# Router logits computed chunk by chunk in the tail of the half before, and read at the head of the next

## The chip, the cores and the metric

One NeuronCore of a Trainium2 chip runs the kernel as one program. The metric is the device time of one execution in microseconds; lower is better. Engines are named PE (TensorE, the matrix engine), ACT (ScalarE), DVE (VectorE), POOL (GpSimd) and SP (SyncE, which here only issues DMAs). PEld is PE's loading of weights.

## The reference

Four layers run over 2048 tokens (2 batches of 1024) of width 256, each of the form x = x + ffn(cond(x)). All is float32. The change touches three routers of layers 2 and 3:

```
L2 cond: s = sigmoid([x, cond] @ W_router.T); top 2 of 8 by s + bias; gates = s / sum   (router "t2", not changed)
L2 ffn:  p = softmax(x @ gate_W.T); top 2 of 8; + shared SwiGLU                         (router "r2")
L3 cond: s = sigmoid([x, cond] @ router_W); top 2 of 8; + shared SwiGLU, GELU experts   (router "t3")
L3 ffn:  p = softmax(x @ Wg); top 1 of 16, at most 160 tokens per expert, GELU experts  (router "r3")
```

A router's logits are a product of all 2048 tokens' features (256 of them) with a matrix of 256 by 8 or 16. For t3 the second half of the router's input is the condition vector, which gives one shift per batch.

## The kernel before, in words

Each layer is two functions, a "cond" half and an "ffn" half: `half_cond(2)`, `half_ffn2`, `half_cond(3)`, `half_ffn3`, in this order. Each half is one block: every engine has its own program in it, written out by hand, and all engines meet at a barrier at its end before any starts on the next. Between layer 2 and layer 3 stands a further pair of barriers, in which semaphores are cleared. Within a block the engines wait for one another by semaphores alone, and each runs its program in the order written.

Tokens are kept in two forms: with tokens on partitions (`xtok`, `ctok`), and "features", with the 256 features on partitions in two lots of 128 (`fx`, `fc`), which PE needs to multiply by them. Tokens come in four chunks of 512.

**The head of a half.** PE computes the router's logits (`Route.pe_logits`, L1406): `logits_in_quadrants` (L336 to L342) runs over two lots of features and four chunks; chunk g writes rows 32g to 32g+31 of PSUM bank 6, so that each chunk has a column quadrant of the PE array. In float32 each product is two passes of PE in the trace. ACT copies the bank to `quads` (`act_quads`, L1409; for t3 a sigmoid with the shift as bias, L1476), PE turns the quads back to tokens on partitions (`pe_turn`, L1413), and DVE picks experts (`picks_of`) and works out where each token goes (`places`). Beside this, ACT and DVE split the features of a chunk and the six pieces of the shared expert's weights into a high and a low part (`features_high`, `weights_high` on ACT; `features_low`, `weights_low` on DVE), for the products of the shared SwiGLU (`Glu`), which PE does as three reduced-precision passes each. PE's first such product (`up_part`) waits for four pieces. In ACT's program the order is: features, four pieces of weights, quads, two pieces. In DVE's it is: features, four pieces, `picks_of`, `places`, and then the work of the shared expert. `half_ffn3` has no shared expert: its head is the router alone.

**The tail of a half.** The last jobs of the shared expert add up a chunk's result, DVE mixes in the routed experts' results, and PE turns each finished chunk to features: `turn_result` (L466 to L474) does eight transposes into banks 6 and 7, and ACT copies the two banks into the feature buffer (`copy_result`, L476 to L479). A turn waits until the chunk before has been copied (`featured`). In `half_cond(2)` and `half_ffn2` there are eight jobs, of which 4 to 7 finish the chunks 0 to 3; the turns of 4 and 5 lie among the shared expert's products, those of 6 and 7 come last (`closing` at L1726, L1859). In `half_cond(3)` chunk 3 finishes with the last job, and chunks 0, 1 and 2 (`early`) follow as DVE mixes them (`mix`). Banks 0 to 5 hold the products of the shared expert; bank 5 is not used after the last of them is multiplied.

Of the kernel before, what the change touches and what calls it, by code (L numbers as in the profile page):

```python
# [51 lines left out]
def build(nc, a, out):  # L52
    ctx = ExitStack()
    with ctx:
# [31 lines left out]
        ident = sb("ident", [P, P])  # L86
        ones = sb("ones", [P, P])
        iota_e = sb("iota_e", [P, E0])
        condT = sb("condT", [P, KD, B])
# [246 lines left out]
        def logits_in_quadrants(pe, feat, wr, bank):  # L336
# [5 lines left out]
            return last  # L342

        def turn_quadrants(pe, quads, bank):

            for q in range(TPC):
                last = pe.transpose(psum[:, bank, q * P:(q + 1) * P], quads[:, q * P:(q + 1) * P], ident[:])
            return last
# [34 lines left out]
        class Glu:  # L383
# [82 lines left out]
            def turn_result(self, pe, tok, c, count):  # L466

                if count:
                    pe.wait_ge(self.featured, 2 * count)
                for k in range(KD):  # L470
                    for q in range(TPC):
                        last = pe.transpose(psum[:, 6 + k, q * P:(q + 1) * P], tok[:, c * TPC + q, k * P:(k + 1) * P], ident[:])
                    last.then_inc(self.turned, 1)
                self.await_featured = 2 * (count + 1)  # L474

            def copy_result(self, act, feat, c, count):  # L476
# [912 lines left out]
        class Route:  # L1389


            def __init__(self, tag, on, feat, wr, E, picks):

                self.feat, self.wr, self.E, self.picks = feat, wr, E, picks
                self.quads = sb(tag + "_quads", [P, CH], on=on)
                self.onehots = sb(tag + "_oh", [P, E, picks * NT], on=on)
                self.hots = [self.onehots[:, :, n * NT:(n + 1) * NT].rearrange("p e i -> p i e") for n in range(picks)]
                self.L = sb(tag + "_L", [P, NT, E], on=on)
                self.work = sb(tag + "_work", [P, picks * NT * E], on=on)
                self.tmp = self.work[:, 0:NT * E].rearrange("p (i e) -> p i e", e=E)  # L1400
                self.top = sb(tag + "_top", [P, picks, NT], on=on)
                self.small = sb(tag + "_small", [P, NT], on=on)
                self.done, self.copied, self.turned, self.asked, self.answered = (
                    sem(f"{tag}_{n}") for n in ("done", "copied", "turned", "asked", "answered"))

            def pe_logits(self, pe):  # L1406
                logits_in_quadrants(pe, self.feat, self.wr, 6).then_inc(self.done, 1)

            def act_quads(self, act):  # L1409
                act.wait_ge(self.done, 1)  # L1410
                act.copy(self.quads[:], psum[:, 6, :]).then_inc(self.copied, 1)

# [40 lines left out]
        class SigmoidRoute(Route):  # L1453


            def __init__(self, tag, on, feat, wr, bias, E):

                super().__init__(tag, on, feat, wr, E, 2)
                self.bias = bias
                self.s = sb(tag + "_s", [P, NT, E], on=on)  # L1460
                self.shift = sb(tag + "_shift", [P, 1], on=on)
                self.gates = sb(tag + "_gates", [P, 2, NT], on=on)
                self.shifted, self.shift_c = sem(tag + "_shifted"), sem(tag + "_shift_c")
# [12 lines left out]
            def act_quads(self, act):  # L1476
                act.wait_ge(self.shift_c, 1)
                act.wait_ge(self.done, 1)
                act.activation(self.quads[:], psum[:, 6, :], ACT.Sigmoid, bias=self.shift[:, 0:1]).then_inc(self.copied, 1)

# [171 lines left out]

        def half_cond(n, wr, bias, units, jobs, split, experts_w, scale, after):


            with ExitStack() as own:
# [15 lines left out]

                route = SigmoidRoute(f"t{n}", own, fx, wr, bias, E2)
                places = Slots(f"p{n}", own, route, runs2[:], SLOT_TILES2, big[:, EXTRA:EXTRA + NT * D],
# [7 lines left out]
                with nc.Block() as block:  # L1682
# [26 lines left out]
                    def _(pe):  # L1709
# [12 lines left out]
                        def turn(j):  # L1722
                            pe.wait_ge(glu.added, 2 * N if j >= N - 2 else 2 * (j + 1))
                            glu.turn_result(pe, ctok, jobs[j][1], j - split)
                        glu.pe_jobs(pe, split, N, between=turn)
                        for j in closing:  # L1726
                            turn(j)
                        for c in early:
                            pe.wait_ge(mixed, N - split + c + 1)
                            glu.turn_result(pe, ctok, c, N - split + c)  # L1730

                    @block.scalar
                    def _(act):
                        glu.features_high(act, 0)
                        for q in range(4):
                            glu.weights_high(act, 0, q)
                        route.act_quads(act)
                        for q in range(4, 6):
                            glu.weights_high(act, 0, q)
                        glu.act_jobs(act, 0, split)  # L1740
                        experts.act_tiles(act, lambda j: glu.weights_high(act, 1, j) if two and j < 6 else None)

                        def copy(j):
                            glu.copy_result(act, fc, jobs[j][1], j - split)
                        glu.act_jobs(act, split, N, between=copy)
                        for j in closing:
                            copy(j)
                        for c in early:
                            glu.copy_result(act, fc, c, N - split + c)
# [44 lines left out]
        def half_ffn2():  # L1794


            with ExitStack() as own:
# [10 lines left out]

                route = SoftmaxRoute("r2", own, fc, wr2, E2, 2)
                places = Slots("s2", own, route, runs2[:], SLOT_TILES2, big[:, EXTRA:EXTRA + NT * D],  # L1810
# [9 lines left out]
                with nc.Block() as block:  # L1820
# [23 lines left out]
                    def _(pe):  # L1844
# [13 lines left out]
                        glu.pe_jobs(pe, split, N, between=turn)  # L1858
                        turn(N - 2)  # L1859
                        turn(N - 1)  # L1860

                    @block.scalar
                    def _(act):
                        glu.features_high(act, 0)
                        for q in range(4):
                            glu.weights_high(act, 0, q)
                        route.act_quads(act)
                        for q in range(4, 6):
                            glu.weights_high(act, 0, q)
# [935 lines left out]
        def layer2():  # L2805
            half_cond(2, wr2c, bias2, ("g2a", "g2b"), [(u, c) for u in range(2) for c in range(NCH)], NCH,
                      a["l2c_routed"], 0.125, "h2a")
            half_ffn2()


        def half_ffn3():
# [11 lines left out]
            with ExitStack() as own:  # L2823
                route = SoftmaxRoute("r3", own, fc, wr3, E, 1)
                places = Slots("s3", own, route, runs0[:, 0:E, :], rounds, big[:, EXTRA:EXTRA + NT * D], None, LANES)
# [387 lines left out]
        def layer3():  # L3213
            half_cond(3, wr3c, bias3, ("g3",), [(0, c) for c in range(NCH)], 3, a["l3c_routed"], 1.0 / 3.0, None)
            half_ffn3()
# [70 lines left out]
```

## Time and profile before

| | |
|---|---|
| time, median of 3 runs | 1571.78 us (1570.13 to 1575.46) |
| profiled execution, its own time | 1574.17 us |
| its span, first to last instruction | 1572.5 us |
| PE / DVE / ACT / POOL busy, share of the span | 87% / 62% / 47% / 26% |
| mean granted clock of PE | 0.938 of full speed |

The span covers the whole program; the three places that the change touches lie near 642, 1211 and 1399 us of it. PE's busy share is an average over stages, and the ends of matmuls are modelled, so what a stage is worth is read from the stage itself: which wait ends last there.

### The profile page before, as it was taken

How to read it: one execution, taken by the hardware profiler on the slowest of the kernel's cores; microseconds unless marked ns; L12 is line 12 of the kernel's file. 1: busy time of each engine (PE TensorE's matmuls, PEld its weight loads, DVE VectorE, ACT ScalarE, POOL GpSimd, SP SyncE). 2: the span in 40 equal slices, each digit the busy share in tenths (PEclk: the TensorE clock that was granted, in tenths of full speed). 3: DMA queues.
4: the chain of work that ended last, by engine and by line, in shares of the span. 5: the costliest groups of instructions: out<-in, count | busy, mean ns of one | idle time of the engine just before them, and what ended most of it. 6: DMA issues, size and time to landing. Idle time of an engine off the chain costs nothing. (4 is left out here: it accounts for less than half of the span.)

```text
span 1572.5 us, 26959 instructions
## 1 busy us (share of the span) xinstructions
PE 1367.5 (87%) x8941; PEld 1033.9 (66%) x8941; DVE 982.7 (62%) x1712; ACT 732.2 (47%) x1066; POOL 415.6 (26%) x348
## 2 busy tenths in 40 slices
PE   7988879764798999798999999999897889956994
PEld 4753333532588988577888888888786679832442
DVE  5766767424754455655777777777465744367876
ACT  3366768212333333333655555555333223326993
POOL 0702222000262420020233333333100444404321
PEclk9999999855899999999999999999999999967997
DMA  4448983452322350150212220220131233353653
GB/s 165 139 161 325 368 326 112 174 181 94 134 88 94 132 185 1 54 227 1 94 37 98 108 107 28 108 107 22 49 113 51 107 117 130 112 181 122 201 173 121
DMA packets 84239, 202.40 MB, mean 129 GB/s; under 512 B 10721, under 2 KB 57698, under 8 KB 77954
## 3 DMA queue, kind: packets, MB, share of 16 engines
q1 hardware_dynamic: 69312, 160.21, 28.8%
q0 software_dynamic: 14784, 40.39, 7.5%
q8 instruction: 78, 1.28, 0.3%
q14 instruction: 63, 0.52, 0.1%
q10 hardware_dynamic: 2, 0.00, 0.0%
HBM read 157.58 MB, written 42.99 MB: 128 GB/s over the span
## 5 line engine op out<-in xcount | busy, mean ns | idle before, releaser
L661 POOL DMA_INDIRECT results<-sb_big,sb_s_out_row x63 | 133.2, 2115 | 457.0 <-ACT sb_big L887 293.2
L961 DVE TENSOR_TENSOR sb_h_split<-sb_big,sb_h_split 128x2048 fp32r<-128x2048 f32 x78 | 178.5, 2289 | 86.8 <-ACT sb_h_split L956 86.8
L956 ACT CAST sb_h_split<-sb_big 128x2048 fp32r x78 | 146.7, 1903 | 33.8 <-issue 32.4
L852 PE MATMUL ps<-sb_big,sb_e_hT 128*128 x624 | 141.0, 379 | 1.1 <-DVE sb_e_hT L1009 1.1
L1101 ACT COPY sb_g_space<-sb_big 128x1024 f32 x120 | 118.5, 1044 | 41.1 <-DMA sb_big<-in_l_routed 22.4
L324 PE MATMUL ps<-sb_h_split 128*128 128x512 f32 x312 | 133.5, 428 | 3.8 <-issue 2.8
L1101 DVE COPY sb_g_space<-sb_big 128x1024 f32 x168 | 108.1, 697 | 43.6 <-DMA sb_big<-in_l_routed 20.7
L852 PEld LDWEIGHTS ps<-sb_big,sb_e_hT 128*128 128x128 f32 x624 | 118.2, 190 | 18.5 <-issue 1.3
L326 PE MATMUL ps<-sb_h_split 128*128 128x512 f32 x312 | 123.8, 397 | 0.0
L1511 POOL DMA_INDIRECT sorted_in<-sb_big,sb_p_slots x64 | 70.1, 1096 | 202.2 <-DVE sb_p_slots L1330 167.2
L325 PE MATMUL ps<-sb_h_split 128*128 128x512 f32 x312 | 123.4, 395 | 0.0
L324 PE MATMUL ps<-sb_g_split,sb_g_ws 128*128 128x512 f32 x256 | 104.5, 408 | 12.8 <-DVE sb_g_product L524 8.4
L1141 PE MATMUL ps<-sb_g_space,sb_e_rT 128*32 128x512 f32 x768 | 94.6, 610 | 14.8 <-issue 7.5
L623 POOL DMA_INDIRECT results<-sb_big,sb_p_out_row x78 | 76.4, 980 | 113.2 <-DVE sb_big L765 112.6
L325 PE MATMUL ps<-sb_g_split,sb_g_ws 128*128 128x512 f32 x256 | 101.9, 398 | 0.0
L326 PE MATMUL ps<-sb_g_split,sb_g_ws 128*128 128x512 f32 x256 | 101.7, 397 | 0.0
L650 POOL DMA_INDIRECT sb_big<-by_token,sb_s_in_row x63 | 63.7, 1010 | 136.8 <-DVE sb_s_out_row L1381 112.6
L499 ACT ACTIVATE sb_g_sg<-ps 128x512 f32<-128x512 f32 x64 | 38.1, 597 | 121.5 <-PE ps L326 121.4
L706 PEld LDWEIGHTS ps<-sb_x_rT,sb_g_sg 128*128 128x128 f32 x624 | 84.8, 199 | 10.6 <-issue 6.6
L706 PE MATMUL ps<-sb_x_rT,sb_g_sg 128*128 128x128 f32 x624 | 86.0, 283 | 6.2 <-DVE sb_g_sg L759 6.2
L324 PE MATMUL ps<-sb_g_ws,sb_g_split 128*128 128x256 f32 x256 | 73.8, 288 | 10.0 <-DVE sb_p_out_row L1381 4.6
L524 DVE TENSOR_TENSOR sb_g_product<-sb_g_sg,ps 128x512 f32<-128x512 f32 x64 | 43.8, 685 | 61.6 <-ACT sb_g_sg L499 60.6
(468 smaller groups left out, 3064.7 us busy)
## 6 DMA issues: line engine op xcount, KB each, us to landing
sb_big<-in_l_routed SPq DMA_DIRECT2D x32, 1024.0 KB, 7.3
sb_big<-in_l2f_routed SPq DMA_DIRECT2D x8, 3072.0 KB, 11.5
sb_big<-in_l_routed SPq DMA_DIRECT2D x32, 512.0 KB, 7.8
sb_big<-results SPq DMA_DIRECT2D x32, 512.0 KB, 7.2
sb_big<-sorted_in SPq DMA_DIRECT2D x18, 512.0 KB, 5.0
sb_e_ring_up<-in_l_experts SPq DMA_DIRECT2D x16, 512.0 KB
sb_e_ring_down<-in_l_experts SPq DMA_DIRECT2D x16, 512.0 KB, 5.3
by_token<-sb_big SPq DMA_DIRECT2D x12, 512.0 KB, 4.2
```

The source lines that it names most:

```text
L324: pe.matmul(to, w[0], x[0], start=start, stop=False)
L325: pe.matmul(to, w[0], x[1], start=False, stop=False)
L326: return pe.matmul(to, w[1], x[0], start=False, stop=stop)
L623: pool.indirect_dma_start(out=results, out_offset=bass.IndirectOffsetOnAxis(ap=places.out_row[:, j:j + 1], axis=0), in_=self.tile(j), in_o ...
L661: pool.indirect_dma_start(out=results, out_offset=bass.IndirectOffsetOnAxis(ap=places.out_row[:, j:j + 1], axis=0), in_=self.tile(j), in_o ...
L706: last = pe.matmul(psum[:, j % 2, f * P:(f + 1) * P], self.own[:, j % 2, lo:lo + P], self.rT[:, j % 2, k * P:(k + 1) * P], start=(k == 0), ...
L852: last = pe.matmul(psum[:, 7, 0:D], self.hT[:, f // TPC, f % TPC * P:(f % TPC + 1) * P], self.weight(place, 2 * KD * self.F + f * D, D), s ...
L956: act.copy(self.own[part][:, 0, :], self.raw(e, part)).then_inc(self.own_high[part], 1)
L961: dve.tensor_tensor(self.own[part][:, 1, :], self.raw(e, part), self.own[part][:, 0, :], ALU.subtract).then_inc(self.own_low[part], 1)
L1101: last = copy(self.own[part][:, g, :], here.rearrange("p s n -> p (s n)"))
L1141: last = pe.matmul(psum[g * W:(g + 1) * W, 2 * part + u % 2, :], self.rT[:, r % 2, k, g * W:(g + 1) * W], self.own[part][:, g, lo:lo + FU] ...
L1511: pool.indirect_dma_start(out=table, out_offset=bass.IndirectOffsetOnAxis(ap=slots[:, n:n + 1], axis=0), in_=rows[:, n % NT, :], in_offset ...
```

## The change

The logits of r2, t3 and r3 are no longer computed at the head of their half. In the half before, after a chunk has been turned and copied to features, PE computes that chunk's logits into its quadrant of bank 5 (`result_logits`, new). The chunks that were turned among the shared expert's products get theirs after the last product, ahead of the closing turns. In the next half `pe_logits` does nothing, and ACT copies bank 5 to the quads ahead of the weights' split. For t3, a one-element sigmoid (`warm`) stands first in ACT's program. The router t2 keeps the old order.

```diff
@@ -85,6 +85,7 @@
         ones = sb("ones", [P, P])
+        warm = sb("warm", [1, 1])
         iota_e = sb("iota_e", [P, E0])
@@ -341,6 +342,12 @@
+        def logits_of_chunk(pe, feat, wr, c, bank):
+
+            for k in range(KD):
+                pe.matmul(psum[c * EQ:(c + 1) * EQ, bank, :], wr[:, k, :], feat[:, k, c * CH:(c + 1) * CH],
+                          start=(k == 0), stop=(k == KD - 1))
+
         def turn_quadrants(pe, quads, bank):
@@ -472,6 +479,13 @@
                 self.await_featured = 2 * (count + 1)
+
+            def result_logits(self, pe, feat, wr, c, count):
+
+                if count == 0:
+                    pe.wait_ge(self.multiplied, self.NF * len(self.jobs))
+                pe.wait_ge(self.featured, 2 * (count + 1))
+                logits_of_chunk(pe, feat, wr, c, 5)
@@ -1389,9 +1403,10 @@
-            def __init__(self, tag, on, feat, wr, E, picks):
+            def __init__(self, tag, on, feat, wr, E, picks, given=False):
                 self.feat, self.wr, self.E, self.picks = feat, wr, E, picks
+                self.given, self.bank = given, 5 if given else 6
                 self.quads = sb(tag + "_quads", [P, CH], on=on)
@@ -1404,11 +1419,13 @@
             def pe_logits(self, pe):
-                logits_in_quadrants(pe, self.feat, self.wr, 6).then_inc(self.done, 1)
+                if not self.given:
+                    logits_in_quadrants(pe, self.feat, self.wr, self.bank).then_inc(self.done, 1)
             def act_quads(self, act):
-                act.wait_ge(self.done, 1)
-                act.copy(self.quads[:], psum[:, 6, :]).then_inc(self.copied, 1)
+                if not self.given:
+                    act.wait_ge(self.done, 1)
+                act.copy(self.quads[:], psum[:, self.bank, :]).then_inc(self.copied, 1)
@@ -1453,9 +1470,9 @@
-            def __init__(self, tag, on, feat, wr, bias, E):
-
-                super().__init__(tag, on, feat, wr, E, 2)
+            def __init__(self, tag, on, feat, wr, bias, E, given):
+
+                super().__init__(tag, on, feat, wr, E, 2, given)
                 self.bias = bias
@@ -1475,8 +1492,9 @@
                 act.wait_ge(self.shift_c, 1)
-                act.wait_ge(self.done, 1)
-                act.activation(self.quads[:], psum[:, 6, :], ACT.Sigmoid, bias=self.shift[:, 0:1]).then_inc(self.copied, 1)
+                if not self.given:
+                    act.wait_ge(self.done, 1)
+                act.activation(self.quads[:], psum[:, self.bank, :], ACT.Sigmoid, bias=self.shift[:, 0:1]).then_inc(self.copied, 1)
@@ -1650,7 +1668,7 @@
-        def half_cond(n, wr, bias, units, jobs, split, experts_w, scale, after):
+        def half_cond(n, wr, bias, units, jobs, split, experts_w, scale, after, next_wr):
@@ -1670,7 +1688,7 @@
-                route = SigmoidRoute(f"t{n}", own, fx, wr, bias, E2)
+                route = SigmoidRoute(f"t{n}", own, fx, wr, bias, E2, n == 3)
                 places = Slots(f"p{n}", own, route, runs2[:], SLOT_TILES2, big[:, EXTRA:EXTRA + NT * D],
@@ -1723,18 +1741,27 @@
                         glu.pe_jobs(pe, split, N, between=turn)
+                        for j in range(split, closing[0]):
+                            glu.result_logits(pe, fc, next_wr, jobs[j][1], j - split)
                         for j in closing:
                             turn(j)
+                            glu.result_logits(pe, fc, next_wr, jobs[j][1], j - split)
                         for c in early:
...
                             glu.turn_result(pe, ctok, c, N - split + c)
+                            glu.result_logits(pe, fc, next_wr, c, N - split + c)
...
                     def _(act):
+                        if route.given:
+                            act.activation(warm[:], ident[0:1, 0:1], ACT.Sigmoid)
                         glu.features_high(act, 0)
+                        if route.given:
+                            route.act_quads(act)
                         for q in range(4):
                             glu.weights_high(act, 0, q)
-                        route.act_quads(act)
+                        if not route.given:
+                            route.act_quads(act)
                         for q in range(4, 6):
@@ -1806,7 +1833,7 @@
-                route = SoftmaxRoute("r2", own, fc, wr2, E2, 2)
+                route = SoftmaxRoute("r2", own, fc, wr2, E2, 2, True)
                 places = Slots("s2", own, route, runs2[:], SLOT_TILES2, big[:, EXTRA:EXTRA + NT * D],
@@ -1856,16 +1883,16 @@
                         glu.pe_jobs(pe, split, N, between=turn)
-                        turn(N - 2)
-                        turn(N - 1)
+                        for n in range(split, N):
+                            if n >= N - 2:
+                                turn(n)
+                            glu.result_logits(pe, fx, wr3c, jobs[n][1], n - split)
...
                         glu.features_high(act, 0)
-                        for q in range(4):
-                            glu.weights_high(act, 0, q)
                         route.act_quads(act)
-                        for q in range(4, 6):
+                        for q in range(6):
                             glu.weights_high(act, 0, q)
@@ -2804,7 +2831,7 @@
             half_cond(2, wr2c, bias2, ("g2a", "g2b"), [(u, c) for u in range(2) for c in range(NCH)], NCH,
-                      a["l2c_routed"], 0.125, "h2a")
+                      a["l2c_routed"], 0.125, "h2a", wr2)
             half_ffn2()
@@ -2821,7 +2848,7 @@
             with ExitStack() as own:
-                route = SoftmaxRoute("r3", own, fc, wr3, E, 1)
+                route = SoftmaxRoute("r3", own, fc, wr3, E, 1, True)
                 places = Slots("s3", own, route, runs0[:, 0:E, :], rounds, big[:, EXTRA:EXTRA + NT * D], None, LANES)
@@ -3211,7 +3238,7 @@
         def layer3():
-            half_cond(3, wr3c, bias3, ("g3",), [(0, c) for c in range(NCH)], 3, a["l3c_routed"], 1.0 / 3.0, None)
+            half_cond(3, wr3c, bias3, ("g3",), [(0, c) for c in range(NCH)], 3, a["l3c_routed"], 1.0 / 3.0, None, wr3)
             half_ffn3()
```

## Rows read from the trace of the kernel before

**Rows 1.** The page's first part: engine, busy us (share of the span), instructions.
```profile
PE 1367.5 (87%) x8941; PEld 1033.9 (66%) x8941; DVE 982.7 (62%) x1712; ACT 732.2 (47%) x1066; POOL 415.6 (26%) x348
```

**Rows 2.** Timeline, end of half_cond(2): start, us, engine, line, operation, out<-in, [idle before <-releaser].
```profile
637.53 0.28 PE L326 MATMUL ps<-sb_g_ws,sb_g_split 128*128 128x256 f32 x1
...
638.60 1.09 PE L472 MATMUL ps<-sb_ident,sb_big 128*128 128x128 f32 x8 [0.79 <-DVE sb_big L1670]
639.29 1.07 ACT L479 COPY sb_big<-ps 128x512 f32<-128x512 f32 x2 [12.03 <-PE ps L472]
...
640.51 1.06 PE L472 MATMUL ps<-sb_ident,sb_big 128*128 128x128 f32 x8 [0.82 <-ACT sb_big L479]
641.17 1.07 ACT L479 COPY sb_big<-ps 128x512 f32<-128x512 f32 x2 [0.81 <-PE ps L472]
```

**Rows 3.** Timeline, head of half_ffn2.
```profile
642.52 0.19 PEld L340 LDWEIGHTS ps<-sb_big,sb_wr 128*32 128x32 f32 x8 [1.19 <-issue]
642.52 1.05 ACT L485 CAST sb_h_split<-sb_big 128x1024 fp32r<-128x1024 f32 x1 [0.28 <-PEq L1682]
642.55 1.92 PE L340 MATMUL ps<-sb_big,sb_wr 128*32 128x512 f32 x16 [0.98 <-PEq L1682]
642.98 0.15 PEld L340 LDWEIGHTS ps<-sb_big,sb_wr 128*32 128x32 f32 x4 [0.27 <-issue]
...
643.48 2.18 ACT L493 CAST sb_h_ws<-sb_wbuf 128x512 fp32r<-128x512 f32 x4
...
644.75 2.49 DVE L517 TENSOR_TENSOR sb_h_ws<-sb_wbuf,sb_h_ws 128x512 fp32r<-128x512 f32 x4
645.56 0.57 ACT L1411 COPY sb_r_quads<-ps 128x512 f32<-128x512 f32 x1
...
646.19 0.66 PE L347 MATMUL ps<-sb_ident,sb_r_quads 128*128 128x128 f32 x4 [1.71 <-ACT sb_r_quads L1411]
647.15 0.28 DVE L1440 COPY sb_r_work<-ps 128x128 f32<-128x128 f32 x1
```

**Rows 4.** Timeline, end of half_ffn2.
```profile
1206.04 1.09 PE L472 MATMUL ps<-sb_ident,sb_big 128*128 128x128 f32 x8 [0.79 <-DVE sb_big L1806]
```

**Rows 5.** Timeline, head of half_cond(3).
```profile
1211.53 1.05 ACT L485 CAST sb_g_split<-sb_big 128x1024 fp32r<-128x1024 f32 x1 [1.85 <-PEq L2762]
...
1214.67 1.28 ACT L1479 ACT_TABLE_LOAD   x1
1215.97 0.69 ACT L1479 ACTIVATE sb_t_quads<-ps,sb_t_shift 128x512 f32<-128x512 f32 x1
...
1217.86 0.29 DVE L1484 COPY sb_t_s<-ps 128x128 f32<-128x128 f32 x1 [1.62 <-PE ps L347]
```

**Rows 6.** Timeline, end of half_cond(3) and head of half_ffn3.
```profile
1385.71 1.09 PE L472 MATMUL ps<-sb_ident,sb_big 128*128 128x128 f32 x8 [0.78 <-DVE sb_big L1670]
...
1389.00 1.09 PE L472 MATMUL ps<-sb_ident,sb_big 128*128 128x128 f32 x8 [2.20 <-DVE sb_big L1782]
...
1395.84 1.97 PE L472 MATMUL ps<-sb_ident,sb_big 128*128 128x128 f32 x8 [1.45 <-DVE sb_big L1782]
...
1402.43 0.59 ACT L1411 COPY sb_r_quads<-ps 128x512 f32<-128x512 f32 x1 [4.00 <-PE ps L340]
...
1403.07 1.12 PE L347 MATMUL ps<-sb_ident,sb_r_quads 128*128 128x128 f32 x4 [0.70 <-ACT sb_r_quads L1411]
...
1404.22 0.43 DVE L1440 COPY sb_r_work<-ps 128x256 f32<-128x256 f32 x1 [8.44 <-PE ps L347]
```

**Rows 7.** Windows there: stretch, its us, PE busy (instructions), granted clock, DMA share, GB/s.
```profile
1388.00:1390.00 2.00, 1.00 (x8) 1.00 0.02 4
1390.00:1392.00 2.00, 0.10 (x1) 0.66 0.00 0
```

**Rows 8.** Timeline of PE in layer 0: float32 products on the whole array, one after another.
```profile
15.17 3.60 PE L189 MATMUL ps<-sb_big,sb_l0c_wb 128*128 128x512 f32 x8
```

**Rows 9.** The chain that ended last, in order of time: its first piece from 1366 us on.
```profile
1398.73 3.67 PE ps L340 x16
```

## The prediction

> **What bounds the kernel now.** I read the page first: PE is busy 87% of the span [rows 1], but that is a mean over halves with different limits, so I went to the timeline around the three seams that the change touches: the end of each half and the first 6 us of the next. Every half is a block that all engines leave and enter together, so its last finisher starts the next half for everyone.
>
> Seam A is the end of half_cond(2). The last product of the hidden rows goes out at 637.53 to 637.81, PE idles 0.79 us for VectorE's last add, then chunk 6 is turned (638.60, 1.09 us), ACT copies it out (ends 640.36), chunk 7 is turned at 640.51, and ACT ends at 642.24 [rows 2]. The next half opens at 642.52. So the tail is a serial relay PE, ACT, PE, ACT; PE is idle only inside the relay.
>
> The head of half_ffn2 [rows 3] shows who is late there. PE does the old logits of all four chunks in 1.92 us. ACT copies the features, then four pieces of weights, then the quadrants at 645.56; PE turns them from 646.19 to 646.85. VectorE splits weights without a pause from 644.75 to 647.24, and its first routing operation stands at 647.15. The reader is to see that this operation has no idle time before it: the logits were ready in time, and VectorE's split of the weights, which is ahead of it in VectorE's program, sets its start.
>
> Seam B, half_ffn2 to half_cond(3), repeats A's tail: again 0.79 us idle, then the turn [rows 4]. In its head ACT loads a table (1.28 us) before the sigmoid of the quadrants, and VectorE does wait, 1.62 us, until 1217.86; ACT began at 1211.53 [rows 5]. That is 6.33 us from the opening.
>
> Seam C, half_cond(3) to half_ffn3, is different. Turns start when VectorE has mixed a chunk, 3.42 us apart (1389.00, one between, 1395.84); the new half has no weights to split, so VectorE waits 8.44 us for PE and starts routing at 1404.22, 5.5 us after the opening near 1398.7 [rows 6]. The chain of work that ended last begins with these logits, 3.67 us [rows 9]. The granted clock fell in this tail, 1.00 in one stretch and 0.66 in the next [rows 7], which doubles PE's durations there.
>
> **The price of a chunk's logits.** Two float32 products, four passes of 512 columns. In rows 3 sixteen passes of four chunks take 1.92 us: four chunks in four column quadrants side by side, four rounds of 0.43 us. In layer 0 eight passes on the whole array, one after the other, take 3.60 us, 0.43 each beside a 0.17 us end [rows 8]. So a pass costs 0.43 us alone or in company, and one chunk alone costs 4 x 0.43 = 1.72 us of PE, about as much as all four together before. Computed chunk by chunk, the same sixteen passes need up to four times the time.
>
> **Seam A, tail.** Chunks 4 and 5 are featured long before, but their logits stand behind the last product in PE's program, so they begin at 637.81. They follow each other. Weight loads show 8, then 4, then 4 [rows 3]: a quadrant takes its second pass's weights while the first runs, the third only when the second starts. So chunk 5's first pass goes out with chunk 4's third: six rounds, 2.58 us, minus the 0.79 us that PE idled: the turn of chunk 6 comes 1.8 us later. Bounds: full overlap (four rounds) 0.93, none (eight) 2.65; I take six, as the weight loads suggest. Then the logits of chunk 6 wait for its copies as the next turn did before, and hold that turn up by 1.72 us. The logits of chunk 7 follow the last copy: 0.12 (the gap from copy to turn in rows 2) + 1.72 + 0.17 = 2.0 us before the block can close. Sum 5.5 us, bounds 4.7 to 6.4. The added wait on the copies has only the next turn behind it, which waited for them anyway. Bank 5 is free: its last product is multiplied before the last down product is issued.
>
> **Seam A, head.** PE's 1.92 us go, but PE idled there. ACT's quadrant copy (0.57 us) moves ahead of six weight pieces; the first piece would end near 644.65 instead of 644.1, and VectorE starts on it at 644.75 [rows 3]. Pieces come every 0.55 us against about 0.62 us that VectorE needs for one, so it stays hidden; without that cover it would cost 0.57. The exp that follows has the same copies ahead of it as before. Gain 0, bounds -0.1 to +0.6; I take 0, since the routing start has no idle time to give back.
>
> **Seam B.** Tail as in A: 5.5 us. Head: the warm-up puts the table load (1.28) and a one-element activation in front of the first feature copy. No row shows so small an activation; it lies between 0 and the 0.69 us of a full one [rows 5], and I take 0.2, near the low end because its length is one. All of ACT's and VectorE's split waits behind that. VectorE needs 4.7 us from the opening to the end of its four pieces (as in rows 3: 642.52 to 647.24), so it ends at 1.28 + 0.2 + 4.7 = 6.2 us, against 6.33 before. Gain 0.1 us; the bounds are a gain of 0.3 and a loss of 0.4. The wait of 1.62 us goes, and the later weights take its place.
>
> In rows 5 the sigmoid starts 1.30 us after its table load began. The Trainium skill, ScalarE: Activation LUTs, section What ACT_TABLE_LOAD costs, counts a further drain and puts a switch at 2.66 us; by that the warm-up would delay this head by 1.4 us more. The trace does not bear it out: 1.30 us, with no gap behind the load.
>
> **Seam C.** Turn of chunk 3 at 1385.71; turn and copies take 1.77 us (638.60 to 640.36), then 0.13 + 1.72 us of logits, a period of 3.6 against VectorE's 3.42. Chunk 0 then turns at 1389.35, chunk 1 at 1392.97, chunk 2 at 1396.6; its copies end at 1398.4, its logits at 1400.4, opening near 1400.7: 2.0 us later. That holds at full clock (2.4 GHz, granted 1.00). Before it fell to half, PE had stood idle between the turns, 0.10 us busy in the stretch of the fall [rows 7]; the logits now fill these gaps, and in rows 2 and 3, where PE works at such a pace, turns keep their 1.09 us. At half clock the turns and logits take 2.6 and 3.6 us, and the opening would come 8.9 us later.
> Head: the quadrant copy comes at once, 0.03 + 0.59, then the turn, 0.05 + 0.66, routing at 1.35 us from the opening instead of 5.5: 4.2 us gained (3.7 at half clock). Sum -2.2; bounds -2.5 and +5.2. I take -2.2. What is late next is VectorE's own routing chain, which stands in the chain that ended last, so the gain is kept.
>
> **Sum.** 5.5 + 5.5 - 0.1 - 2.2 = +8.7 us. The profiled execution took 1574.17 us (span 1572.5), 2.39 above the median of the runs; it becomes 1582.9, and the median 1571.78 becomes 1580.5. Its own range, with both ends of the tails and of the heads but full clock in seam C, is 1578 to 1583. SP's and POOL's first transfers of each half are issued at the opening and move with it.
>
> By the Trainium skill, TensorEngine Tiling (Array Packing), section Key Properties, different tiles load weights and multiply in parallel; read strictly, chunks 4 and 5 run side by side, and the sum would be 8.7 - 2 x 0.86 = 7.0, or 1578.8, inside that range.
>
> **Rivals.**
> 1. Not slower: a pass alone in its quadrant streams twice as fast, 0.215 us, since three quadrants don't share the feed. Then A and B cost 6 x 0.215 - 0.79 + 0.86 + 1.15 = 2.5 each, C pays 0.4 in the tail and gains 4.2; sum 5.0 - 3.8 - 0.1 = +1.1, 1572.9. It decides below about 0.3 us a pass. Against it: 0.43 in rows 8, with the whole array as one tile.
> 2. The clock falls in seam C as it did before: +5.2 there instead of -2.2, sum 16.1, 1587.9. For it: [rows 7]; against it: the added passes fill the gaps.
> 3. ACT pays the table load twice over before it copies, once for the load and as long again until it is ready: 1.28 us more in B's head, 1581.8. Against it: in rows 5 the sigmoid starts right behind the load. The Trainium skill's rule above (ScalarE: Activation LUTs) is this case.
> 4. The warm-up's load is hidden in the 1.85 us before the opening [rows 5], or heads gain by what I don't see: for faster by over 0.3% they would have to give back over 13 us, and the idle time of VectorE in A's and B's heads is 0 and 1.62.
>
> **How the numbers follow.** Forecast 0.67, rival 1 0.11, rival 2 0.09, rival 3 0.05, rival 4 0.08 (0.06 faster, 0.02 within). A measurement of this kernel tells about 0.3%, 4.7 us, from no change; slower begins at 1576.5. Forecast and rivals 2 and 3 are slower: 0.81, of which I move 0.02 to no change for forecasts that fall short. Faster 0.06, same 0.15, slower 0.79. The range 1575 to 1588 holds the forecast and rivals 2 and 3, and leaves out most of 1 and 4.
>
> **What would show it.** Right: between the last two turns of A and B 3.6 us instead of 1.91; four passes about 0.43 us apart in each; the routing start 4.6 us after the opening of half_ffn2 as now, about 6.2 in half_cond(3), about 1.4 in half_ffn3; clock 1.00 through seam C's tail. Wrong: passes 0.2 us apart, a routing start more than 1 us earlier in A's or B's head, or a half-clock tail in C.

## The result and the profile after

The changed kernel took 1579.02 us, median of 7 runs (1578.79 to 1582.45). The kernel before, run beside it, took 1572.77 us, median of 7 (1570.13 to 1575.46). The ratio is 1.0043, 95% interval 1.003 to 1.0057: some 6 to 7 us slower. A second comparison later (`after_again`) gave 1.0035 (1.0022 to 1.0048). The forecast was 1580.5 us, 8.7 us slower. The profiled execution took 1580.34 us.

The page of the kernel after, first part; it answers to [rows 1]:

```profile
span 1578.6 us, 26962 instructions
PE 1377.4 (87%) x8941; PEld 1033.3 (65%) x8941; DVE 981.9 (62%) x1712; ACT 731.7 (46%) x1067; POOL 416.3 (26%) x348
```

The matmuls are as many as before, 8941, and ACT has one operation more (1067). So hardly any work was added: the loss lies in where the work stands and in how fast it runs there. The timeline of the kernel after, end of half_cond(2) and head of half_ffn2; it answers to [rows 2] and [rows 3]:

```profile
635.58 0.28 PE L327 MATMUL ps<-sb_g_ws,sb_g_split 128*128 128x256 f32 x1
...
635.79 1.92 PE L348 MATMUL ps<-sb_big,sb_wr 128*32 128x512 f32 x8
...
636.24 0.12 PEld L348 LDWEIGHTS ps<-sb_big,sb_wr 128*32 128x32 f32 x2 [0.31 <-issue]
...
636.67 0.12 PEld L348 LDWEIGHTS ps<-sb_big,sb_wr 128*32 128x32 f32 x2 [0.31 <-issue]
...
637.63 1.09 PE L479 MATMUL ps<-sb_ident,sb_big 128*128 128x128 f32 x8
...
638.33 1.07 ACT L493 COPY sb_big<-ps 128x512 f32<-128x512 f32 x2 [13.02 <-PE ps L479]
...
639.46 1.90 PE L348 MATMUL ps<-sb_big,sb_wr 128*32 128x512 f32 x4 [0.73 <-ACT sb_big L493]
...
641.29 1.09 PE L479 MATMUL ps<-sb_ident,sb_big 128*128 128x128 f32 x8
...
643.11 1.90 PE L348 MATMUL ps<-sb_big,sb_wr 128*32 128x512 f32 x4 [0.73 <-ACT sb_big L493]
...
645.28 1.04 ACT L499 CAST sb_h_split<-sb_big 128x1024 fp32r<-128x1024 f32 x1 [2.23 <-PEq L1700]
...
649.91 0.28 DVE L1457 COPY sb_r_work<-ps 128x128 f32<-128x128 f32 x1
...
660.90 0.17 DVE L1332 TENSOR_SCALAR sb_s_count<-ps 128x8 int32<-128x8 f32 x1 [3.85 <-PE ps L1319]
```

Three readings. The logits of the two early chunks, eight passes, take 1.92 us; those of one lone chunk, four passes, take 1.90. The turns of the two late chunks stand 3.66 us apart (637.63, 641.29) instead of 1.91, and the logits of the last stand between its copy and the opening. From the last product to the opening it is 9.70 us, where it was 4.99 (637.53 to 642.52).

Seam B, half_ffn2 to half_cond(3), has the same tail, 11.26 us instead of 6.56, with this head in the timeline of the kernel after; it answers to [rows 4] and [rows 5]:

```profile
1221.15 1.28 ACT L1757 ACT_TABLE_LOAD   x1 [3.78 <-PEq L2789]
...
1222.44 0.20 ACT L1757 ACTIVATE sb_warm<-sb_ident 1x1 f32<-1x1 f32 x1
...
1222.55 1.03 ACT L499 CAST sb_g_split<-sb_big 128x1024 fp32r<-128x1024 f32 x1
...
1223.48 0.67 ACT L1497 ACTIVATE sb_t_quads<-ps,sb_t_shift 128x512 f32<-128x512 f32 x1
...
1227.16 0.28 DVE L1502 COPY sb_t_s<-ps 128x128 f32<-128x128 f32 x1
```

Seam C in the same timeline; it answers to [rows 6]:

```profile
1394.51 1.09 PE L479 MATMUL ps<-sb_ident,sb_big 128*128 128x128 f32 x8 [0.79 <-DVE sb_big L1688]
...
1396.42 1.88 PE L348 MATMUL ps<-sb_big,sb_wr 128*32 128x512 f32 x4 [0.82 <-ACT sb_big L493]
...
1398.23 1.09 PE L479 MATMUL ps<-sb_ident,sb_big 128*128 128x128 f32 x8
...
1405.54 1.09 PE L479 MATMUL ps<-sb_ident,sb_big 128*128 128x128 f32 x8
...
1407.35 1.90 PE L348 MATMUL ps<-sb_big,sb_wr 128*32 128x512 f32 x4 [0.73 <-ACT sb_big L493]
...
1409.53 0.59 ACT L1428 COPY sb_r_quads<-ps 128x512 f32<-128x512 f32 x1 [2.23 <-PEq L1700]
...
1410.17 0.65 PE L354 MATMUL ps<-sb_ident,sb_r_quads 128*128 128x128 f32 x4 [0.91 <-ACT sb_r_quads L1428]
...
1410.86 0.42 DVE L1457 COPY sb_r_work<-ps 128x256 f32<-128x256 f32 x1 [6.29 <-PE ps L354]
```

Turns 3.65 to 3.72 us apart, then routing 16.35 us after the first turn, where it was 18.51 (1385.71 to 1404.22). From the first turn to the routing's copy the granted clock is 1.00; in the tail of before it had fallen [rows 7]. A window's line gives the stretch, its length in us, the busy time of PE, PEld, DVE, ACT and POOL, PE's granted clock, the DMA engines' share and GB/s:

```profile
1394.51:1410.86 16.35, 12.40 (x52) 5.27 (x52) 9.89 (x24) 5.61 (x10) 0.94 (x3) 1.00 0.03 11
```

The chain of the kernel after that ended last starts with the quadrant copy; the 3.67 us of logits of [rows 9] have left it:

```profile
1409.53 0.59 ACT sb_r_quads L1428
```

**One profile was not enough.** Between the first profiles of the two kernels seam A costs not 4.7 but 6.9 us. I follow it to the places' count (line 1318 before, 1332 after), VectorE's first operation that waits for the up products and the places behind them on PE. It stood 13.40 us after the opening before and stands 15.62 us after it now. The routing starts 4.63 us after the opening in both. In the windows of the kernel after, from the opening to the first up product and from there to the count PE is almost idle at first, and the granted clock is at its lower level, 1.2 GHz, for part of both:

```profile
645.28:650.05 4.77, 0.66 (x4) 0.42 (x5) 3.69 (x6) 4.75 (x9) 0.00 (x0) 0.79 0.83 274
650.05:660.90 10.85, 10.85 (x39) 8.81 (x40) 5.71 (x18) 4.90 (x6) 0.00 (x0) 0.78 0.22 73
```

The same two windows of the kernel before:

```profile
642.52:647.29 4.77, 2.58 (x20) 0.92 (x21) 3.69 (x6) 4.75 (x9) 0.00 (x0) 1.00 0.83 274
647.29:655.92 8.63, 8.63 (x39) 7.19 (x40) 5.76 (x19) 4.92 (x6) 0.00 (x0) 1.00 0.27 91
```

The same 39 matmuls take 10.85 us instead of 8.63, in both without a pause. The first up product comes 4.77 us after the opening in both. So the difference is the clock alone. Is that the change's doing, or one execution's?

### The profile page after: what moved, and what is told of

It reads as the page before. It is cut to its first block and busy times, and to the rows that moved or that the text cites. A ratio compares the mean times of both kernels' runs of the same rounds, so it can differ in the third digit from the quotient of the medians.

```text
span 1578.6 us, 26962 instructions
## 1 busy us (share of the span) xinstructions
PE 1377.4 (87%) x8941; PEld 1033.3 (65%) x8941; DVE 981.9 (62%) x1712; ACT 731.7 (46%) x1067; POOL 416.3 (26%) x348
## 3 DMA queue, kind: packets, MB, share of 16 engines
q1 hardware_dynamic: 69312, 160.21, 28.7%
q8 instruction: 78, 1.28, 0.3%
```

## The experiments

My theory: each of tails A and B pays 4.7 us because a lone chunk's logits cost as much PE time as four chunks together; the heads of A and B lose because PE, without the old logits, sits idle and enters the up products at the lower clock; seam C gains 2.2 us. The rival for the heads: the clock falls there in some executions whatever the code.

**Seam C alone** (`only_r3`): the other two routers are as before.

```
-route = SoftmaxRoute("r2", own, fc, wr2, E2, 2, True)
+route = SoftmaxRoute("r2", own, fc, wr2, E2, 2)
-route = SigmoidRoute(f"t{n}", own, fx, wr, bias, E2, n == 3)
+route = SigmoidRoute(f"t{n}", own, fx, wr, bias, E2, False)
```

> Seam C of the change alone: the logits of router r3 in the tail, the other two routers computed in their heads as before. Theory (a lone chunk's logits cost 1.9 us behind each turn, but most of that lies in the pauses of the turns, and the head's 4.2 us go; -2.16 us from the first turn of the last half to the routing's copy, as in the kernel after): about 2 us faster than the kernel before, 1570.6 where that shows 1572.8, ratio 0.9986, and the routing's copy stands 16.3 to 16.4 us after that tail's first turn. Rival (the gain in seam C is there only because the work ahead of it came late in the kernel after): 18.5 us as before, ratio 1.000.

Measured: 1570.68 against 1571.26 us, ratio 0.999 (0.9976 to 1.0004). The routing stood 16.36 us after the first turn (1387.18 to 1403.54), so the rival falls; the 2.2 us are there in the trace, and the times can't tell them from no change.

**Seam C alone, logits one turn later** (`r3_late`).

```
 for c in early:
     pe.wait_ge(mixed, N - split + c + 1)
     glu.turn_result(pe, ctok, c, N - split + c)
-    glu.result_logits(pe, fc, next_wr, c, N - split + c)
+    turned.append((c, N - split + c))
+    glu.result_logits(pe, fc, next_wr, *turned[-2])
+glu.result_logits(pe, fc, next_wr, *turned[-1])
```

> As the kernel with seam C alone, but each chunk's logits are issued behind the next chunk's turn, so that they run while ScalarE copies that turn's result, and only the last chunk's stand behind the last copy. Theory (what the tail of seam C lost is the wait of each turn for the logits ahead of it): turns stand about 3.0 us apart rather than 3.65, the opening comes some 0.4 us later than before instead of 2.0, and the kernel is about 3.8 us faster than before, 1569.0, ratio 0.9976. Rival (the turns are held by VectorE's mixing of the results, not by the logits): the period stays at 3.65 and the ratio is that of seam C alone, 0.9986.

Measured: 1567.84 against 1571.26 us, ratio 0.9979 (0.9965 to 0.9994). Timeline of this kernel:

```profile
1382.68 1.09 PE L479 MATMUL ps<-sb_ident,sb_big 128*128 128x128 f32 x8 [0.78 <-DVE sb_big L1688]
...
1385.97 1.09 PE L479 MATMUL ps<-sb_ident,sb_big 128*128 128x128 f32 x8 [2.20 <-DVE sb_big L1814]
...
1386.99 1.90 PE L348 MATMUL ps<-sb_big,sb_wr 128*32 128x512 f32 x4
...
1389.38 1.09 PE L479 MATMUL ps<-sb_ident,sb_big 128*128 128x128 f32 x8 [0.49 <-DVE sb_big L1814]
...
1392.80 1.09 PE L479 MATMUL ps<-sb_ident,sb_big 128*128 128x128 f32 x8 [0.49 <-DVE sb_big L1814]
...
1393.82 2.70 PE L348 MATMUL ps<-sb_big,sb_wr 128*32 128x512 f32 x8
...
1398.13 0.42 DVE L1457 COPY sb_r_work<-ps 128x256 f32<-128x256 f32 x1 [5.38 <-PE ps L354]
```

Theory and rival each had a half. The turns no longer wait for logits; they wait 0.49 us for VectorE's mixing (L1814), so the period is 3.41 us, as before the change, and not 3.0. The logits lie inside it. From the first turn to routing it is 15.45 us, 3.06 less than before and 0.9 less than with the change's order; the 3.8 expected were too many. This version beats both kernels.

**Seam A alone** (`only_r2`) and **seam B alone** (`only_t3`): the other two routers are as before, by edits like those above.

> Seam A of the change alone: router r2's logits in the tail of the half ahead. Theory (the tail pays 4.7 us, and the head another 2.2 us because TensorE, without its old logits, stands idle ahead of the first up products and runs them at half clock): from the last product to the places' count 25.3 us where the kernel before has 18.4, so some 6.9 us slower, ratio 1.0044. Rival (the predicted terms: tail 5.5, head 0, at full clock): 5.5 us slower or less, ratio 1.0035, the count 13.4 us after the opening as before, and the clock at 1.00 throughout the head.

> Seam B of the change alone: router t3's logits in the tail of the half ahead, the sigmoid's table read ahead. Theory (tail 4.7 us, head 1.1 us from the fall of the clock to half): 25.3 us from the last product to the places' count where the kernel before has 19.6, so 5.8 us slower in that place, ratio 1.0037, less up to 1.5 us where the half-clock spell that the kernel before shows later on falls away. Rival (the predicted terms, tail 5.5, head -0.1): the count stands 13.0 us after the opening as before.

Measured: seam A 1578.19 us, ratio 1.0035 (1.0021 to 1.0049); seam B 1576.34 us, ratio 1.0022 (1.001 to 1.0035). From the last product to the count it was 25.27 and 25.48 us, as the theory said. Seam B's time stayed under the 1.0037 of its theory; the 1.5 us that the theory allowed to come back did come back, 28.66 us instead of 30.15 in the stretch behind the head. The three seams alone add up to 0.0035 + 0.0022 - 0.0010 = 0.0047, against 0.0043 and 0.0035 for the whole change. But these two runs and the ones above also show the seams that they leave unchanged, and there seam A's count stood 14.86 to 15.00 us after the opening three times out of three. So the theory's 2.2 us for head A rested on a lucky profile of before.

**The kernel before again, twice** (no edit).

> The kernel before once more, for its profile alone. Theory 2 of the heads: the clock falls in the head of seam A too and the places' count stands 14.9 to 15.0 us after the opening. Theory 1: the clock is at 1.00 there and the count stands at 13.4 us, as in the first profile.

> The kernel before a third time, for its profile alone. Theory 1: the count 13.4 us after the opening in seam A as in its first two profiles. Theory 2: anywhere from 13.4 to 15.0, as in the three kernels whose seam A is that of before.

Measured: 13.40 us once more, then 14.88. The two windows of the second profile, and then of the third:

```profile
637.49:642.26 4.77, 3.88 (x20) 1.08 (x21) 3.69 (x6) 4.60 (x8) 0.00 (x0) 0.64 0.82 274
642.26:650.89 8.63, 8.63 (x39) 7.19 (x40) 5.76 (x19) 5.17 (x7) 0.00 (x0) 1.00 0.27 91
```

```profile
639.78:644.55 4.77, 2.58 (x20) 0.92 (x21) 3.69 (x6) 4.75 (x9) 0.00 (x0) 0.98 0.82 274
644.55:654.66 10.11, 10.11 (x39) 8.26 (x40) 5.74 (x19) 4.90 (x6) 0.00 (x0) 0.84 0.23 78
```

In the second profile the clock is low ahead of the up products, at 0.64 while the old logits run, and back at 1.00 when the products start: the count comes as early as at full clock. In the third, with the 2.58 us of PE work of the first profile, the clock falls at the start of the up products. Both theories were too simple: the unchanged head pays for a fall in four profiles of six, and in a fifth the low stretch comes early enough to cost nothing.

**Old logits kept in the heads** (`busy_heads`, and `busy_heads_2`, the same kernel): extra work, into a bank that nobody reads.

```
 if not self.given:
     logits_in_quadrants(pe, self.feat, self.wr, self.bank).then_inc(self.done, 1)
+elif self.picks == 2:
+    logits_in_quadrants(pe, self.feat, self.wr, 6)
```

> As the kernel after, and in the heads of routers r2 and t3 TensorE computes the old logits too, into a spare bank, and nobody reads them: extra work, thrown away, so that TensorE does in the head what it did before the change. Theory 1 (TensorE's clock falls in the changed heads because the old logits no longer keep it busy): the clock stays at 1.00 for the first 6 us of both heads, the places' count comes 13.4 us after the opening in seam A instead of 15.6 and 13.0 to 14.4 instead of 14.1 in seam B, 2 to 3 us faster than the kernel after, ratio to before 1.0025. Theory 2 (the unchanged heads fall too, as three of the four later profiles with an unchanged seam A show, 14.9 to 15.0 us, and the first profile of before with 13.4 was the odd one): the count 14.9 to 15.0 us after the opening in seam A, a gain of 0.6 us, ratio 1.004.

> The kernel after once more, as the partner of the next run. Both theories: the places' count 15.6 us after the opening in seam A and 14.1 in seam B, 30.0 and 30.4 us in all between the neighbouring VectorE operations that frame the two seams; ratio to before 1.0043.

> The kernel after with the old logits computed in the heads of r2 and t3 too and thrown away, once more, since its first profile showed the clock at 1.00 in seam A and the count 13.39 us after the opening, while its times showed no gain. Theory 1 (without the old logits the clock falls in the head, always): the count 13.4 us after the opening in seam A again, and 1 to 2.5 us faster than the kernel after on the same chip. Theory 2 (the clock falls in some executions with either code, and the old logits only make it rarer): a count anywhere from 13.4 to 15.0 us, and times that can't be told from those of the kernel after.

The windows of the second of them:

```profile
643.42:648.19 4.77, 2.52 (x21) 0.92 (x21) 3.70 (x6) 4.75 (x9) 0.00 (x0) 1.00 0.83 275
648.19:656.83 8.64, 8.64 (x39) 7.18 (x40) 5.75 (x19) 4.90 (x6) 0.00 (x0) 1.00 0.27 91
```

In both profiles the count is back at 13.4 us (13.39, 13.41) and the clock at 1.00; in the kernel after it was 15.61 once more. So behind the change's tail it is the missing logits that make head A slow, as far as two profiles against four can show it; the next experiment limits that. In seam B theory 1's full clock did not come: the clock is 0.72 from the opening to the first up product in the first of the two, and the count stands at 13.66 and 13.71. The time did not follow either: 1579.64 us, ratio 1.0047 (1.0029 to 1.0066), and 1579.03, ratio 1.0047 (1.0031 to 1.0064), against 1580.03 for the kernel after beside it, ratio 1.0035 (1.0022 to 1.0048). In these profiles 2.2 us in seam A and 0.6 in seam B are won, and about 1.1 us is lost in the stretch ahead of seam A (194.2 us instead of 193.1), whose code is the same, and where seam B alone and seam C alone show 194.3 and 194.2 as well; what remains is below what the times can tell.

**Logits of two chunks together** (`tail_together`): the early pair behind the first late turn, the late pair at the end.

```
-turn(N - 2); logits(early pair first), logits(N - 2); turn(N - 1); logits(N - 1)
+turn(N - 2); logits(early pair); turn(N - 1); logits(N - 2), logits(N - 1)
```

> As the kernel after, but in the tails of seams A and B the logits of the first two of the last four chunks stand behind the first of the two late turns (while ScalarE copies it), and those of the last two stand together at the end; seam C as in the kernel after. Theory (a tail's 4.71 us are 0.93 for the first logits ahead of the first late turn, 1.8 for the lone pass between the turns, 2.0 for the last one): the first turn comes 0.9 us earlier, the second stands 3.0 us behind it instead of 3.66, the end is unchanged, so 8.1 us from the last product to the opening of seam A instead of 9.70 and 9.7 instead of 11.26 in seam B; some 3.1 us faster than the kernel after, ratio to before 1.0024 instead of 1.0043. Rival (the logits of two chunks don't run side by side where the second is released later): the end grows by 1.7 us and the tails stay at 9.7 and 11.3.

Measured: 1575.45 us, ratio 1.0023 (1.0005 to 1.0042); tails of 7.93 and 9.49 us, 1.77 shorter each. The times alone don't tell it from the kernel after, as the intervals overlap; the tails do. Timeline of this kernel, seam A:

```profile
637.36 1.09 PE L479 MATMUL ps<-sb_ident,sb_big 128*128 128x128 f32 x8 [0.78 <-DVE sb_big L1688]
...
638.38 1.92 PE L348 MATMUL ps<-sb_big,sb_wr 128*32 128x512 f32 x8
...
640.23 1.09 PE L479 MATMUL ps<-sb_ident,sb_big 128*128 128x128 f32 x8
...
641.25 2.70 PE L348 MATMUL ps<-sb_big,sb_wr 128*32 128x512 f32 x8
```

The second pair is released 0.8 us apart and still overlaps: 2.70 us where one after the other would take 3.8. The rival falls.

This kernel also bears on the heads, as its head A is without the old logits too. Its two windows:

```profile
644.22:648.98 4.76, 0.65 (x4) 0.42 (x4) 3.68 (x6) 4.74 (x9) 0.00 (x0) 1.00 0.83 275
648.98:659.19 10.21, 10.21 (x39) 8.34 (x40) 5.74 (x18) 4.91 (x6) 0.00 (x0) 0.83 0.23 77
```

With 0.65 us of PE work the clock stays at 1.00 up to the first up product and falls only behind it, as in the third profile of before, and the count stands 14.97 us after the opening, like an unchanged head that fell. So the missing logits do not by themselves make the 15.6 us. Whether the shorter tail ahead or the one execution made the difference, a single profile can't tell.

**Without the warm-up** (`no_warm`).

```
-if route.given:
-    act.activation(warm[:], ident[0:1, 0:1], ACT.Sigmoid)
```

> As the kernel after, but without the small activation that has the sigmoid's table read ahead in seam B: ScalarE casts the features first and loads the table ahead of the logits' sigmoid. Theory (VectorE's routing stands behind its splits of features and weights, which start with the cast, and the table load of 1.28 us ahead of the cast delays them all): from the last product to the cast 9.9 us instead of 11.3 plus 1.4, the routing's copy 4.7 us behind the cast as in seam A, and the places' count 1.3 us earlier after the last product than the kernel after's 25.3; ratio to before 1.0035. Rival (the load is paid on the way to the sigmoid and the splits aren't on the path, as the prediction's term of the head takes it): the count stays at 25.3 us and the ratio at 1.0043.

Measured: 1579.86 us, ratio 1.0051 (1.0032 to 1.0069); the last product to the count 25.41 us. My theory fell. Timeline of this kernel, from its opening at 1217.82:

```profile
1217.82 1.04 ACT L499 CAST sb_g_split<-sb_big 128x1024 fp32r<-128x1024 f32 x1 [3.79 <-PEq L2787]
...
1218.88 1.28 ACT L1497 ACT_TABLE_LOAD   x1
...
1218.90 1.23 DVE L525 TENSOR_TENSOR sb_g_split<-sb_big,sb_g_split 128x1024 fp32r<-128x1024 f32 x1 [0.49 <-ACT sb_g_split L499]
...
1220.77 3.21 ACT L507 CAST sb_g_ws<-sb_wbuf 128x512 fp32r<-128x512 f32 x6
...
1221.41 2.50 DVE L531 TENSOR_TENSOR sb_g_ws<-sb_wbuf,sb_g_ws 128x512 fp32r<-128x512 f32 x4 [1.28 <-ACT sb_g_ws L507]
```

VectorE now splits the features 1.4 us earlier and then waits 1.28 us for ScalarE's first weight piece, which stands behind table load and sigmoid in either order. The routing's copy and the first up product stand 6.00 and 6.14 us after the opening; with the warm-up it was 6.01 and 6.15.

**The heads, all profiles.** Us from the last product to the opening (tail) and from the opening to the count (head); "on" is from seam B's count to VectorE's first take of a shared-expert result, which is the same code everywhere.

| profile | A tail | A head | B tail | B head | on |
|---|---|---|---|---|---|
| before, three profiles | 4.99, 4.99, 4.99 | 13.40, 13.40, 14.88 | 6.56, 6.56, 6.56 | 13.00, 12.98, 14.29 | 30.15, 30.17, 28.66 |
| seam C alone; its late form | 5.00, 4.99 | 15.00, 14.86 | 6.56, 6.56 | 14.30, 13.03 | 28.67, 30.15 |
| seam B alone | 4.99 | 14.99 | **11.27** | **14.21** | 28.66 |
| seam A alone | **9.70** | **15.57** | 6.56 | 13.78 | 30.14 |
| after, two; without warm-up | **9.70, 9.70, 9.71** | **15.62, 15.61, 15.73** | **11.26, 11.26, 11.27** | **14.08, 14.44, 14.14** | 28.65, 28.65, 28.67 |
| logits of two chunks together | **7.93** | **14.97** | **9.49** | **14.73** | 28.66 |
| old logits kept, two | **9.70, 9.71** | 13.39, 13.41 | **11.26, 11.26** | 13.66, 13.71 | 28.66, 28.67 |

Bold is changed code. The tails repeat to 0.01 us; the heads of unchanged code scatter by 1.6. Means of the unchanged heads and of those behind the change's own tails: head A 14.42 (six) and 15.63 (four), +1.2; head B 13.56 (six) and 14.22 (four), +0.66, but 29.66 and 28.66 in the stretch behind it, -1.0. Where head B took 14 us or more, the stretch behind it took 28.7; where it took 13.8 or less, 30.1, but for the two profiles with the old logits kept, which have the shorter of both. So in the kernel after the price paid in head B is handed back behind it.

## Why the prediction was right, and where it was not

Summed from these means: tails +4.71 twice, head A +1.2, head B and the stretch behind it -0.3, seam C -2.15, and -0.5 in the same-code stretch behind it (33.71 to 33.2 us): 7.7 us, against 5.5 to 6.8 by the two ratios. The forecast was 8.7. The untouched layers ahead vary by more than that between profiles (431.6 to 437.1 us from VectorE's first operation on an input to one in half_cond(2)), so the rest is not resolved.

- **Price of a pass.** Held: four passes of a lone chunk 1.90 us with its end, turns 3.66 apart where 3.6 was forecast. Rival 1 (0.215 us a pass) falls by the same rows.
- **First two chunks in the tails.** Missed: six rounds, 1.8 us, were taken from the groups of weight loads. The loads come in twos, 0.43 us apart, for both chunks at once, and the eight passes take four rounds, 1.92 us. The turn of chunk 6 came 2.05 us after the last product instead of 1.07: about 1.0, near the lower bound of 0.93. This term of 1.8 was mis-sized by 0.8, once in each tail. By the Trainium skill, TensorEngine Tiling (Array Packing), section Key Properties, different tiles load weights and multiply in parallel; the trace agrees, 1.92 us for two tiles and 1.90 for one. The prediction's own sum for that case, 7.0 us, was nearer than its 8.7.
- **Last chunk.** Held: opening 3.99 us after the last turn instead of 2.01, 2.0 as worked out.
- **Head of half_ffn2.** Missed: "Gain 0". The routing start stood 4.63 us after the opening as forecast, but it isn't what the head waits for. PE goes through the up products before the places, so the head's end is their start (4.77 us in both kernels) plus their duration, and that hangs on the clock, a term that the forecast left out of this head. Behind the change's tails the head was 1.2 us longer in the mean, and giving PE its old logits back made it 13.4 us again. "PE idled there" was right, and the old logits were still worth something there. Why is shown only in part: with them the clock was at 1.00 through the up products in four profiles of eight and fell at their start in four; without them it fell ahead of the first up product in four of five, and behind it in the fifth, where the tail was shorter. What sets where the fall lands stays open. The Trainium skill, TensorE: Matmul & The Clock Gate, section What's actually happening, has the lower rate as the default and activity as what lifts it. The rows agree only in part: 0.66 us of work went with 0.79 and 2.52 with 1.00, but before's third profile had 2.58 us and fell all the same, and the kernel with the logits of two chunks together held 1.00 with 0.65.
- **Head of half_cond(3).** The routing's 6.2 us came out at 6.01, the small activation at the 0.20 us assumed, and table load to activation at 1.29, so rival 3 falls; and neither head gave anything back, so rival 4 falls too. The measure was again the wrong one: the first up product stands 6.15 us after the opening (5.94 before), and it waits for VectorE's split of the weights, which starts 3.60 us after the opening, and 3.59 without the warm-up.
- **Seam C.** Held: -2.16 against -2.2, period 3.65 to 3.72 against 3.6, routing 1.33 us after the opening against 1.35, the clock at 1.00 through the tail; rival 2 falls.

So the likeliest case came true with two terms off in opposite directions: the tails smaller by 0.8 each, head A larger by 1.2. That the sum came out as near as it did is in part luck.

## What to carry to other kernels

Splitting a matmul that uses four array tiles at once into per-tile pieces costs up to four times the engine time; it pays only where the pieces fall into waits that are there anyway (seam C, best one turn late), and pieces that are due near each other should be issued together. When work is taken away from an idle engine, ask what the engine's clock does without it, and follow the seam to the first operation that waits for that engine, not to the first one that uses the moved result. Compare seams over several profiles before putting a difference of 1 or 2 us down to an edit.

## What the runs showed of the hardware

- Two chunks in two column quadrants, issued one after the other, run fully side by side, 1.92 us for eight passes; the second, released 0.8 us late, joins the first in mid-run, 2.70 us for both.
- With identical code PE's clock fell or held in the same head from one execution to the next: 39 matmuls in 8.63 or 10.11 us. Two heads with the same small PE work ahead of the products differed as well: 0.65 us in 4.76 at a granted clock of 1.00, 0.66 us in 4.77 at 0.79.
- A one-element activation takes 0.20 us, and the next operation started 0.11 us after it began.
